# Three float32r passes for the B and C projections of a state-space block

**Trace summary.** How to read it: one execution, slowest core, us unless ns; L and a number is a source line. 1 busy time by engine, 2 the same in 40 slices (tenths; PEclk the granted TensorE clock), 3 DMA queues, 4 the chain that set the end, 5 groups by cost and what they waited for, 6 DMA issues and landing times. The chain is left out here.

```text
span 1555.1 us, 28557 instructions
## 1 busy us (share of the span) xinstructions
PE 1441.1 (93%) x7836; PEld 1191.1 (77%) x7836; DVE 1128.7 (73%) x3201; ACT 902.7 (58%) x1773; POOL 753.1 (48%) x802
## 2 busy tenths in 40 slices
PE   4999999999999999977999999999998999999998
PEld 4888888887777777765887878788876777777776
DVE  5677776777777777775777776776776777777775
ACT  3555555566666666665455455455445676676665
POOL 1210000126666566653455454544565666666665
PEclk9999999999999999999999999999999999999999
DMA  6000000013132133121011101101102232232232
GB/s 173 4 1 0 0 0 0 0 56 110 56 109 109 55 108 109 57 107 55 8 49 56 41 15 55 55 1 55 56 0 69 103 124 97 89 120 103 87 115 75
DMA packets 42263, 96.44 MB, mean 62 GB/s; under 512 B 4499, under 2 KB 24394, under 8 KB 41162
## 3 DMA queue, kind: packets, MB, share of 16 engines
q1 hardware_dynamic: 37964, 92.95, 17.1%
q10 hardware_dynamic: 4222, 2.60, 0.6%
HBM read 90.68 MB, written 4.85 MB: 61 GB/s over the span
## 5 line engine op out<-in xcount | busy, mean ns | idle before, releaser
L385 POOL TENSOR_TENSOR kl<-AF,kh 128x512 fp32r<-128x512 f32 x288 | 371.6, 1291 | 235.0 <-ACT kh L673 234.9
L1510 DVE SCALAR_TENSOR_TENSOR PS<-PS,b1n,AF 128x512 f32<-128x512 f32 x256 | 193.8, 757 | 122.8 <-ACT AF L664 118.5
L288 PE MATMUL PS<-AR,w1h 128*128 128x512 f32 x576 | 235.5, 409 | 18.7 <-DVE AF L1525 17.8
L664 ACT ACTIVATE AF<-PS,b1n 128x512 f32<-128x512 f32 x288 | 197.5, 686 | 95.0 <-PE PS L290 94.9
L290 PE MATMUL PS<-AR,w1l 128*128 128x512 f32 x576 | 228.4, 396 | 0.0
L289 PE MATMUL PS<-AR,w1h 128*128 128x512 f32 x576 | 228.0, 396 | 0.0
L673 ACT ACTIVATE kh<-AF 128x512 fp32r<-128x512 f32 x288 | 181.3, 629 | 55.8 <-PE PS L290 47.5
L1525 DVE TENSOR_TENSOR AF<-PS,AF 128x512 f32<-128x512 f32 x256 | 176.8, 691 | 10.6
L288 PEld LDWEIGHTS PS<-AR,w1h 128*128 128x128 f32 x576 | 108.7, 189 | 68.0 <-DVE AF L1525 43.3
L1202 PE MATMUL PS<-wt,AF 128*128 128x256 f32 x512 | 134.5, 410 | 0.0
L288 PE MATMUL PS<-kh,w2h 128*128 128x512 f32 x288 | 122.3, 425 | 10.2 <-POOL kl L385 10.1
(11 more groups left out here) (274 smaller groups left out, 3123.9 us busy)
## 6 DMA issues: line engine op xcount, KB each, us to landing
AF<-cw_rows SPq DMA_DIRECT2D x128, 512.0 KB, 5.4
AF<-decay_rows SPq DMA_DIRECT2D x8, 2048.0 KB, 7.2
X<-in_L_attn_a_Q_dram SPq DMA_DIRECT2D x8, 512.0 KB, 3.9
out_dram<-X SPq DMA_DIRECT2D x16, 256.0 KB, 2.3
AF<-in_L_ffn_rw_dram ACTq DMA_DIRECT2D x1, 1024.0 KB
AF<-in_L_ffn_rw_dram ACTq DMA_DIRECT2D x1, 512.0 KB
cw_rows<-cwT SPq DMA_DIRECT2D x32, 16.0 KB
AF<-in_L_attn_b_W_in_dram ACTq DMA_DIRECT2D x1, 384.0 KB
```

The lines of the kernel that those rows point to most:

```text
L288: pe.matmul(dst, ah, bh, start=start, stop=False)
L385: pool.tensor_tensor(gl[:, o, :], gw[:, p % 3, :], fp(gh[:, o, :]), ALU.subtract).then_inc(s["f_lo"], 1)
L664: act.activation(sil[:, o, :], PS[:, 2 * o, :], ACT.Silu, bias=b1[:, ORD[p], 0:1]).then_inc(s["f_s"], 1)
L1510: m = dve.scalar_tensor_tensor(gw[:, 0, :] if p == 0 else h, h, b1[:, ORD[p], 1:2], sil[:, o, :], ALU.add, ALU.mult)
```

**Starting point.**

| | before |
|---|---|
| median of 3 runs | 1561.36 us |
| profiled execution, its own time | 1556.93 us |
| its span | 1555.1 us |
| TensorE busy | 1441.1 us (93%) |
| VectorE busy | 1128.7 us (73%) |
| ScalarE busy | 902.7 us (58%) |
| GpSimd busy | 753.1 us (48%) |
| mean granted clock of TensorE | 0.985 |

**Task.**

```python
zxbcdt = einsum('bld,ed->ble', x, W_in)              # z 256, x 256, B 128, C 128, dt 4
dt  = softplus(dt + dt_bias)
xBC = silu(conv1d_causal(xBC, conv_w, taps=4) + conv_b)
h_t = h_(t-1) * exp(dt_t * A) + (dt_t * x_t) (outer) B_t   # 4 heads of 64, state 128
y_t = h_t . C_t + D * x_t
out = rmsnorm(y * silu(z)) * norm_w @ W_out.T
```

**Change tried.** From batch 1 on, B and C are made by `mm3` from a high and a low part of `wx` and of x^T. ScalarE copies each transposed half out of PSUM a second time, rounded to float32r, as the high part. GpSimd subtracts it from x^T for the low part, in tiles 1 and 3 of the batch before. The parts lie in buffers of the expert stage. `wx` is split once by GpSimd in the attention stage. The transposes of the next half, and `m_steps`, also wait for the second copy. Batch 0 keeps the float32 product.

```diff
--- before.py
+++ after.py
@@ -97,6 +97,8 @@
         wid = sb("wid", [H, D])
         cw = sb("cw", [P, 4, TAPS])
         wx = sb("wx", [P, 2, NS])
+        wxh = sb("wxh", [P, 2, NS], f32r)
+        wxl = sb("wxl", [P, 2, NS], f32r)
         wt = sb("wt", [P, TAPS, DI])
         cbp = sb("cbp", [P, 2])
         c0 = sb("c0", [P, 7])
@@ -200,6 +202,11 @@
         frs = sb("frs", [P, G4])
         fxh = part(1, [2, GT])
         fxl = part(1, [2, GT])
+
+        def split_rows(hf, par):
+
+            return (gh[:, par], gl[:, par]) if hf else (fxh[:, par], fxl[:, par])
+
         gh = kh[:].rearrange("p (o n) -> p o n", o=2)
         gl = kl[:].rearrange("p (o n) -> p o n", o=2)
         cwB = part(0, [2, NE, GT])
@@ -226,7 +233,7 @@
         names = """ld_x ld_w ld_m ld_s su_w su_bc su_bcs su_rot su_mf su_m su_tp su_tpc su_dve su_fin su_n2 su_sc su_c0 ld_t ld_f su_bt
             a_bn a_ag a_ve a_rs a_xn a_tr a_kh a_kl a_xf a_qp a_qh a_ql a_vp a_vf a_S a_nm a_nb a_ex a_pt a_ptc
             a_pv a_oc a_ss a_nc a_cl a_pw a_fc a_x
-            m_bn m_ag m_ve m_rs m_nm m_xn m_tr m_xf m_dp m_sp m_ex1 m_dt m_cs m_dec m_ea m_dq m_dc m_dw
+            m_bn m_ag m_ve m_rs m_nm m_xn m_tr m_xf m_xh m_xl su_wx m_dp m_sp m_ex1 m_dt m_cs m_dec m_ea m_dq m_dc m_dw
             m_db0 m_db1 m_px m_t3 m_cn m_cv m_xz m_xs m_zs m_G m_bt m_xb m_L m_mt m_xdt m_xw m_xD m_hc m_in m_y1 m_yx m_ie
             m_st m_h m_y4 m_sq m_ms m_rr m_yt m_ytc m_o m_x m_pad o_done""".split()
         names += """f_bn f_ag f_ve f_rs f_nm f_xn f_tr f_xh f_xf f_xl f_gl f_lg f_th f_cw f_ct f_ctc
@@ -440,6 +447,10 @@
             rows_power(0, "a")
             attend(0, False)
 
+            pool.wait_ge(s["su_tpc"], 1)
+            pool.tensor_copy(wxh[:], wx[:]).then_inc(s["su_wx"], 1)
+            pool.wait_ge(s["su_wx"], 1)
+            pool.tensor_tensor(wxl[:], wx[:], fp(wxh[:]), ALU.subtract).then_inc(s["su_wx"], 1)
             pool.wait_ge(s["ld_f"], 16 * N_F)
             pool.tensor_copy(b2r[:], b2f[:]).then_inc(s["su_w"], 1)
             pool.wait_ge(s["su_w"], 1)
@@ -474,6 +485,14 @@
             experts(0)
 
 
+            def split_lo(b, hf, par):
+
+                h, l = split_rows(hf, par)
+                pool.wait_ge(s["m_xh"], b * 2 + hf - 1)
+                pool.wait_ge(s["m_xf"], b * 2 + hf + 1)
+                reached(pool, s["m_px"], (b - 2) * 4 + 2 * hf + 2)
+                pool.tensor_tensor(l, xT2[:, par, PADW + hf * HS:PADW + (hf + 1) * HS], fp(h), ALU.subtract).then_inc(s["m_xl"], 1)
+
             def root(n, t):
                 pool.wait_ge(s["m_ms"], n + 1)
                 reached(pool, s["m_x"], n - T + 1)
@@ -521,6 +540,8 @@
                         root(n - 1, (t - 1) % T)
                     if not (last and t == T - 1):
                         scaled_rows(*follow(b, t, par))
+                    if t in (1, 3) and not last:
+                        split_lo(b + 1, t // 2, 1 - par)
                     if last and t == 0:
                         e_power(NG)
                     if last and t == 2:
@@ -556,9 +577,12 @@
                 if hf == 0:
                     reached(act, s["m_xz"], (b - 1) * T)
                     reached(act, s["m_px"], (b - 1) * 4)
+                    reached(act, s["m_xl"], (b - 2) * 2)
                     reached(act, s["m_dp"], b - 1)
                 act.activation(xT2[:, par, PADW + hf * HS:PADW + (hf + 1) * HS], PS[:, norm_bank(b), :],
                                ACT.Copy).then_inc(s["m_xf"], 1)
+                if not (isinstance(b, int) and b == 0):
+                    act.activation(split_rows(hf, par)[0], PS[:, norm_bank(b), :], ACT.Copy).then_inc(s["m_xh"], 1)
 
             def m_softplus_exp(b):
                 act.wait_ge(s["m_sp"], b * SPN + 2)
@@ -906,6 +930,7 @@
                 q = b * 2 + hf
                 pe.wait_ge(s["m_xn"], (q + 1) * HT)
                 reached(pe, s["m_xf"], q)
+                reached(pe, s["m_xh"], q - 2)
                 if hf == 0:
                     reached(pe, s["m_dc"], b)
                 for t in range(HT):
@@ -915,6 +940,7 @@
             def m_steps(b, par):
 
                 pe.wait_ge(s["m_xf"], b * 2 + 2)
+                reached(pe, s["m_xh"], b * 2)
                 for c in range(T):
                     m = pe.matmul(PS[:, norm_bank(b), c * H:(c + 1) * H], xT2[:, par, PADW + c * P:PADW + (c + 1) * P], wdt[:],
                                   start=True, stop=True)
@@ -942,7 +968,13 @@
                 else:
                     reached(pe, s["m_t3"], b * 6 + 2 * k)
                 c = slice(PADW + hf * HS, PADW + (hf + 1) * HS)
-                pe.matmul(PS[:, conv_bank(b, hf), :], wx[:, k, :], xT2[:, par, c], start=True, stop=True).then_inc(s["m_px"], 1)
+                if isinstance(b, int) and b == 0:
+                    m = pe.matmul(PS[:, conv_bank(b, hf), :], wx[:, k, :], xT2[:, par, c], start=True, stop=True)
+                else:
+                    pe.wait_ge(s["su_wx"], 2)
+                    pe.wait_ge(s["m_xl"], b * 2 + hf - 1)
+                    m = mm3(pe, PS[:, 0, :], wxh[:, k, :], wxl[:, k, :], *split_rows(hf, par))
+                m.then_inc(s["m_px"], 1)
 
             def m_first(n_after, p):
                 if n_after == 1:
```

**After the run.** Run time went up by 0.8%.

The changed kernel takes 1572.22 us (median of 9 runs, 1567.5 to 1575.8) against 1558.12 us for the kernel before (9 runs). The ratio is 1.008, with a 95% interval of 1.0061 to 1.0099: 0.8% slower, outside the predicted range of 1553 to 1568 us.

A forecast was written before the change was run, and what follows sets the result against it. TensorE was taken to mostly set the pace in the state-space stage. Terms -4.8 and +2.9 us, subtractions hidden, sum to -1.9 us; with some freed time lost waiting for the SiLU, 1560 us was likeliest, range 1553 to 1568.

The forecast's parts named there:

- three passes instead of one float32 product: State-space stage, projections of B and C: 28 of 32 take 0.69 instead of 0.86 us of TensorE, 4.8 us less.
- step-size products wait for the second copy: TensorE's step-size products wait for ScalarE's second copy, ending about 800.36 instead of 799.95: 0.41 us a batch, 2.9 us.
- 14 subtractions on GpSimd: State-space stage, 1.29 us each, 18 us in all, expected hidden in GpSimd's 2.40 us wait before the joined rows.
- The way to the other side: Subtractions land before carried state and joined rows: 18 us added, 4.8 saved, 1574.6 us; slower by over 0.5% given 0.13.

**Why the prediction was wrong.**

Predicted were 1560 us, with a range of 1553 to 1568; the changed kernel took 1572.22 us, 0.8% more than the kernel before. The main cause is that GpSimd's subtraction holds up VectorE. The VectorE operations on SBUF that begin during it, the softplus operation of tile 1 and the last tap of tile 3, end 14 to 39 ns after it, however short they are by themselves. VectorE's taps on the tail of the half before (one of the three shifted products by which it adds up the convolution of B and C, on 1 to 3 columns) take 0.21 us by themselves. Of the changed kernel's 48 such taps 18 began during a GpSimd operation on 256 or 512 columns, and all 18 were held up: 13 ended 14 to 18 ns after it, and 5 that began in its last 0.1 us ended 16 to 19 ns after GpSimd's next one. The one on one column that meets the subtraction in tile 3 took 1.09 us. This tap stands ahead of the SiLU, the SiLU ahead of TensorE's products of B and C, and TensorE is the engine that sets the pace. Without the 14 subtractions, and all else as in the changed kernel, the time was 1559.07 us, 0.9988 of the kernel before (0.9973 to 1.0004). The hold in tile 1 reaches the pace too: from a batch's first mean-square operation to its second it took, in most batches, 7.84 us before, 8.35 without the subtractions and 9.01 in the changed kernel.

The Trainium skill, in the page "SBUF — State Buffer", section "Who interferes with whom", states this rule: VectorE and GpSimd share one pair of SBUF ports, held exclusively for a whole instruction, and a VectorE instruction with two SBUF inputs contends with a GpSimd instruction that reads SBUF. The trace agrees for the tap: it has two SBUF inputs and went from 0.21 to 1.09 us, while taps whose first input is in PSUM kept their 0.74 to 0.75 us. Two measurements go beyond this rule or against it. The softplus operation of tile 1 has one SBUF input and a constant, and the subtraction held it up 7 times of 7. And with GpSimd operations on one column, which read SBUF too, the tap that began 0.19 us into one kept its 0.21 us, 7 times of 7, so that here a read of SBUF by GpSimd did not hold the tap until the operation's end.

The steps of the prediction, one by one, with the stage measured from its first to its last mean-square operation (435.9 us before, 449.2 us after, 13.2 us more by unrounded starts):

| step | predicted | measured | how |
|---|---|---|---|
| three passes instead of one float32 product, 28 times | -4.8 us | -4.7 us | kernel with neither subtractions nor the wait for the copy, against before |
| step-size products wait for the second copy, 7 times | +2.9 us | +4.0 us | changed kernel against the one with the high part copied from SBUF |
| 14 subtractions on GpSimd | 0 | +14.0 us | adding them to the first kernel of this table while that wait stays away (13.7 us when it is there) |
| sum | -1.9 us | +13.2 us | changed kernel against before |

1. The gain of the projections came out as forecast, 4.7 against 4.8 us, but not by the price that it was worked out from. The prediction took the three passes to hold TensorE for 0.69 us, their distance elsewhere in the kernel, against 0.86 us for the float32 product. Here they held it for 0.78 us, and they started 0.08 us sooner behind the operation ahead of them. Together that is 0.16 us a projection, or 4.4 us for 28, close to the 0.17 us of the prediction, by luck in so far as the earlier start was no part of its working.

2. The stall of the step-size products behind the copy was named, in the right place, and sized at 0.41 us a batch. They started 0.44 us later and the tile grew by 0.51 us. Removing the wait gave 4.0 us of the stage where 2.9 were forecast, so this term was sized too small; with it the kernel took 1.008 and without it 1.0051 of the time before.

3. The step that failed is "I expect it to be hidden", said of the 14 subtractions, which put them into the sum at nothing. It argued that GpSimd idles 2.40 us ahead of the joined rows, more than the 1.29 us that a subtraction takes. That is true of GpSimd: it still idles 1.84 us there after the change. But the idle time of an engine shows only what the added work costs that engine. Here the cost fell on VectorE, whose busy time rose from 1128.7 to 1145.5 us with not one instruction more, and the 14 subtractions cost 14.0 us of the stage.

4. The way to the other side that the prediction named, subtractions that make the carried state and the joined rows late, was put at 1574.6 us. That this is close to the measured 1572.22 us is luck, as the mechanism is another. Through the whole stage VectorE waited for GpSimd once in the changed kernel, 0.69 us behind its last tile, and did so in the kernel before as well. With each subtraction replaced by two one-column operations, which hold GpSimd for 1.1 us, the time was 1563.95 us, and the last tap was back at 210 ns on average. With the second subtraction of each batch only moved from tile 3 to tile 4, where the VectorE operations beside it read PSUM and kept their lengths, it was 1563.59 us, 1.0012 of before (0.9998 to 1.0026). That gave back 6.8 us of the stage; the rest was not split further. GpSimd's lateness has a smaller part: the short operations kept 4.9 us over the kernel without subtractions, 3.3 of them in the stage, and in that trace it shows again as a longer VectorE operation, 517 against 192 ns on average.

5. The clock made the loss larger, and the prediction had no term for it. In seven batches TensorE stands still until the SiLU is done, 1.81 to 1.86 us before and 2.68 to 2.74 us after, and the granted clock falls from 2.4 to 1.2 GHz during this or within 2 us of its end, for a stretch. All low stretches but the one that ends the kernel add up to 44.4 us before and 58.0 us after. At half speed TensorE loses half of each, so by this estimate up to 6.8 us of the 13.2 us are lost there and not in the waits themselves. How much of the 6.8 us TensorE would have spent waiting anyhow was not separated. Nor does the length of the standstill settle that of the stretch: with the second subtraction moved, the standstills were back at their old length, while the low stretches still added up to 51.2 us. The Trainium skill, "TensorE: Matmul & The Clock Gate", section "What's actually happening", has the same two states and makes recent activity decide between them; the trace agrees in that, before and after the change, the low clock came with the standstill in each of the seven batches.

The trace of the kernel before had the evidence. The softplus operation of tile 1 took 0.34 us there and ended 34 ns after a GpSimd operation, while it takes 0.17 us where only a GpSimd operation on one column runs beside it, as in the run with the short operations. And 11 of the 48 taps took 0.38 to 0.79 us there instead of 0.21 us, and ended 13 to 17 ns after a GpSimd operation. A look at which VectorE operations stand beside the slot of the subtraction, and at what hangs on them, would have named the two that grew.

**What to carry to other kernels.**

Before work is put into GpSimd's idle time, list VectorE's operations in the same stretch that read only SBUF. They may end only when the added operation does, so that one on a single column can take nearly as long as the added one on 512. Put a long GpSimd operation beside VectorE operations that read PSUM, and away from those that feed the pacing engine: with one subtraction per batch moved by one tile the ratio to the kernel before fell from 1.008 to 1.0012. Where TensorE already stands still for nearly two microseconds once a batch, make nothing wait there longer, as the low clock that comes with it can be paid on top.

**What the runs showed of the hardware.**

- VectorE operations on SBUF alone that were begun during a GpSimd operation on 256 or 512 columns, in the changed kernel: the tap on 1 or 2 columns was held up 18 times of 18 until 14 to 19 ns after the end of this GpSimd operation or of the next; the softplus operation with a constant on 32 columns, 7 of 7, until 36 to 39 ns after the subtraction's end. Not held up were a reciprocal on 32 columns (8 times, 353 ns throughout), the row statistics (18 times, about 0.28 us), and the one-column mean-square operation (56 times, about 147 ns).
- A GpSimd operation on one column, 0.55 us long, did not hold up such operations: softplus operations with two SBUF inputs that began during one took 191 to 194 ns, 35 times of 35 in the changed kernel up to 1140 us, and the one-column tap 209 to 211 ns, 7 of 7 in the run with the short operations.
- The three float32r passes and the float32 product they replace, 128 x 128 weights and 512 columns, differ by about 0.16 us for a tile, so the passes pay for themselves only if their parts come nearly free.
- In the kernels before and after, a low clock came once in each of the seven batches with the standstill of tile 3. With the subtractions left out that standstill had its old length, and the low stretches added up to 44.4 us again; with the second subtraction moved it had its old length too, and they added up to 51.2 us.
